# Matmul operands cut from 128 zero-padded partitions to the 3 and 12 that hold data, in a graph-network kernel

## The diff under test

The encode weights `w_rows` and the features `feat` become 12 partitions high, `b_rows` and the ones that multiply it 3 partitions. The memsets that cleared the rest go, and the count of one semaphore follows.

```diff
-                V.memset(keep["ones_p"][:], 1.0)
+                V.memset(keep["ones3"][:], 1.0)
...
-                V.memset(keep["b_rows"][:], 0.0)
-                V.memset(keep["w_rows"][:], 0.0)
...
-                    PE.matmul(ps_qk[u][:], keep["ones_p"][:], keep["b_rows"][:, 0:2 * C], start=True, stop=False)
+                    PE.matmul(ps_qk[u][:], keep["ones3"][:], keep["b_rows"][:, 0:2 * C], start=True, stop=False)
...
-                    PE.matmul(ps_o[:, 0:C], keep["ones_p"][:], keep["b_rows"][:, 2 * C:3 * C], start=True, stop=False)
+                    PE.matmul(ps_o[:, 0:C], keep["ones3"][:], keep["b_rows"][:, 2 * C:3 * C], start=True, stop=False)
...
-        feat = s.sb("feat", [P, RP, 2, ED], BF16)
+        feat = s.sb("feat", [FR, RP, 2, ED], BF16)
...
-                V.memset(feat[:], 0.0).then_inc(cleared, 1)
-                dve.wait_ge(cleared, 1)
                 V.memset(feat[0:3], 1.0).then_inc(cleared, 1)
...
-                dve.wait_ge(cleared, 3)
+                dve.wait_ge(cleared, 2)
...
-                        dve.wait_ge(cleared, 3 + LAG)
+                        dve.wait_ge(cleared, 2 + LAG)
...
-w_rows=kit.sb("w_rows", [P, C], BF16)
+w_rows=kit.sb("w_rows", [3 + 3 * EP, C], BF16)
...
-ones_p=kit.sb("ones_p", [P, P], BF16), b_rows=kit.sb("b_rows", [P, 3 * C], BF16)
+ones3=kit.sb("ones3", [3, P], BF16), b_rows=kit.sb("b_rows", [3, 3 * C], BF16)
```

More of the change, by code:

```diff
@@ L2386, in build @@
         kit = Kit(nc, whole, "k_")
-        keep = dict(ident=kit.sb("ident", [P, P]), w_rows=kit.sb("w_rows", [P, C], BF16), iota_row=kit.sb("iota_row", [P, P]), iota_p=kit.sb("iota_p", [P, 1]))
+        keep = dict(ident=kit.sb("ident", [P, P]), w_rows=kit.sb("w_rows", [3 + 3 * EP, C], BF16), iota_row=kit.sb("iota_row", [P, P]), iota_p=kit.sb("iota_p", [P, 1]))
         with ExitStack() as part:
@@ L2390, in build @@
             keep.update(
-                x_all=kit.sb("x_all", [P, NT, C]), w_proj=kit.sb("w_proj", [P, 2, C]), ones_p=kit.sb("ones_p", [P, P], BF16),
-                b_rows=kit.sb("b_rows", [P, 3 * C], BF16), gq=kit.sb("gq", [P, 2, 4, P]), own_blk=kit.sb("own_blk", [P, 2, P]), lin_blk=kit.sb("lin_blk", [P, 2, P]),
+                x_all=kit.sb("x_all", [P, NT, C]), w_proj=kit.sb("w_proj", [P, 2, C]), ones3=kit.sb("ones3", [3, P], BF16),
+                b_rows=kit.sb("b_rows", [3, 3 * C], BF16), gq=kit.sb("gq", [P, 2, 4, P]), own_blk=kit.sb("own_blk", [P, 2, P]), lin_blk=kit.sb("lin_blk", [P, 2, P]),
                 den_blk=kit.sb("den_blk", [P, 2, P]), ls=kit.sb("ls", [P, 2]), v0=kit.sb("v0", [P, 2]))
```

## The computation

```python
xn = _layernorm(x)
x = x + gnn(xn, ...) + mix(xn[None], ...)[0]
x = x + ffn(_layernorm(x)[None], ...)[0]

# gnn, the part in which the change mostly acts (H=8 heads of D=32)
h = (x @ W.T).reshape(n, H, D)
h_src, h_dst = h[src], h[dst]
enc = relu(edge_attr @ edge_W.T + edge_b).reshape(-1, H, D)
alpha = einsum('ehd,hd->eh', h_src, a_src) + einsum('ehd,hd->eh', h_dst, a_dst) + sum(enc * h_dst, -1)
alpha = where(alpha >= 0, alpha, 0.2 * alpha)
attn = segment_softmax(alpha, dst)
out = segment_sum(h_src * attn[..., None], dst) + bias

# mix, the bias terms only
qkv = x @ Wqkv.T + bqkv
out = y_attention @ Wproj.T + bproj
```

## Baseline

| | before |
|---|---|
| median of 3 runs | 3948.9 us (3943.6 to 3955.1) |
| profiled execution | 3943.6 us, span 3941.8 us |
| TensorE matmul busy | 3559.5 us (90%) |
| VectorE busy | 2669.2 us (68%) |
| ScalarE busy | 2309.7 us (59%) |
| granted TensorE clock, mean | 0.951 |
| encode matmuls (L1657), 128*128, 512 columns | 904, 273.5 us busy, mean 385 ns |
| identity matmuls (L1704) | 790 |
| bias matmuls (L908 and L1230) | 49 and 49 |
| memsets of `feat` (L1828), `b_rows` (L598), `w_rows` (L599) | 912, 378 and 165 ns |

### Its profile

One profiled execution on the slowest core, in us unless ns is written; L12 is line 12 of the kernel. 1 busy time (PEld: TensorE's weight loads), 2 busy tenths in 40 slices (PEclk: granted clock), 3 DMA queues, 4 the chain that ended last, 5 costly groups with the idle time before them and its releaser, 6 DMA issues. The chain is left out here.

```text
span 3941.8 us, 80427 instructions
## 1 busy us (share of the span) xinstructions
PE 3559.5 (90%) x22765; PEld 1837.6 (47%) x22765; DVE 2669.2 (68%) x5473; ACT 2309.7 (59%) x6074; POOL 1789.7 (45%) x1859
## 2 busy tenths in 40 slices
PE   5599979987999999999999999998699999999999
PEld 4344423323444444444444444444366666666665
DVE  8399823338999999989999999998633233333333
ACT  4466546645778788878778777777333333333332
POOL 4177766656676666766667666665000000000000
PEclk8699989998999999999999999999769999999999
DMA  7667767767777788878777778776220000000000
GB/s 217 172 212 215 219 218 233 234 195 219 223 229 230 225 233 231 233 219 233 223 224 229 228 227 227 227 225 181 67 75 1 10 10 0 9 9 0 9 9 9
DMA packets 378173, 629.74 MB, mean 160 GB/s; under 512 B 83912, under 2 KB 245063, under 8 KB 377536
## 3 DMA queue, kind: packets, MB, share of 16 engines
q1 hardware_dynamic: 277266, 356.80, 28.6%
q0 software_dynamic: 93408, 257.23, 24.4%
q10 hardware_dynamic: 7104, 11.01, 0.8%
HBM read 520.59 MB, written 104.12 MB: 158 GB/s over the span
## 5 line engine op out<-in xcount | busy, mean ns | idle before, releaser
L1645 POOL DMA_INDIRECT s_rows<-scratch_src_rows,s_idx_w x1312 | 1265.6, 965 | 615.3 <-issue 373.6
L1855 DVE SCALAR_TENSOR_TENSOR s_enc<-s_enc,s_a_dst,s_ps_d 128x512 f32<-128x512 f32 x904 | 632.6, 741 | 79.2 <-PE s_ps_d L1672 70.5
L2303 DVE SCALAR_TENSOR_TENSOR kx_y_all<-e_ps_o,kx_gate,kx_y_all 128x256 f32 (+1 forms) x392 | 173.6, 480 | 685.2 <-PE e_ps_o L2358 685.2
L1938 DVE TENSOR_TENSOR s_rows<-s_rows,s_ps_x 128x1024 f32<-128x1024 f32 x452 | 546.1, 1208 | 11.5 <-ACT s_a_w L1781 10.4
L1750 ACT ACTIVATE s_enc<-s_ps_f 128x1024 f32<-128x1024 f32 x452 | 460.4, 1019 | 156.1 <-PE s_ps_f L1657 139.6
L1708 PE MATMUL s_ps_a<-s_rows,s_hot_e 128*64 128x264 f32 x3616 | 524.8, 413 | 3.0 <-DVE s_rows L1938 2.9
L1795 ACT ACTIVATE s_hot_e<-k_iota_row,s_rel_w 128x64 f32<-128x64 f32 x1808 | 480.6, 338 | 0.0
L2317 ACT ACTIVATE ke_sums<-e_ps,kx_b,kx_g 128x448 f32<-128x448 f32 x224 | 162.2, 724 | 513.8 <-PE e_ps L2337 513.8
L1704 PE MATMUL s_ps_a<-ke_sums,k_ident 128*128 x790 | 264.2, 417 | 108.6 <-DVE ke_sums L1931 70.8
L2337 PE MATMUL e_ps<-kx_xT,ke_sums 128*128 (+1 forms) x896 | 348.9, 543 | 6.2 <-PEq L180 6.2
L2358 PE MATMUL e_ps_o<-ke_sums 128*128 128x256 f32 x1568 | 347.6, 379 | 0.0
(11 more groups left out here) (283 smaller groups left out, 5132.6 us busy)
## 6 DMA issues: line engine op xcount, KB each, us to landing
s_table<-scratch_dst_parts SPq DMA_DIRECT2D x904, 96.0 KB
s_rows<-scratch_pre_rows SPq DMA_DIRECT2D x124, 528.0 KB
s_relb<-scratch_rel_rows SPq DMA_DIRECT2D x226, 256.0 KB
scratch_pre_rows<-n_rows SPq DMA_DIRECT2D x62, 528.0 KB
scratch_pre_rows<-m_rows SPq DMA_DIRECT2D x62, 528.0 KB
s_rows<-scratch_src_rows,s_idx_w POOLq DMA_INDIRECT x1312
s_feat<-scratch_step_parts SPq DMA_DIRECT2D x226, 54.0 KB
s_pen_w<-scratch_pen_rows SPq DMA_DIRECT2D x228, 48.1 KB
```

Of the source, the lines that this page charges most:

```text
L1645: pool.indirect_dma_start(out=rows[:, d % R, m, :], out_offset=None, in_=scr["src_table"], in_offset=bass.IndirectOffsetOnAxis(ap=idx_w[:, ...
L1855: V.scalar_tensor_tensor(out=enc[:, d % 2, c, :], in0=enc[:, d % 2, c, :], scalar=a_dst[:, c:c + 1], in1=ps_d[:, c, :], op0=ALU.add, op1=A ...
L1938: V.tensor_tensor(v, v, by.unsqueeze(3).to_broadcast([P, TD, H, HD]), ALU.mult).then_inc(weighed, 1)
```

## On the chip

The edit cost 1.2% of the run time.

The changed kernel takes 3997.0 us (median of 4 runs, 3996.3 to 3997.9) against 3951.9 us of the kernel before: ratio 1.0117, 95% interval 1.0100 to 1.0135, slower by 45 us. The profiled execution took 3997.7 us, with a span of 3995.8 us; the mean granted TensorE clock is 0.945, before 0.951. That of the kernel before (3943.6 us) was one of its faster ones, so the two traces differ by 54 us and not by 45.

A forecast was written before the change was run, and what follows sets the result against it. The prediction took TensorE to pace the edge stage. Encode shape changes +50 us, bias matmuls +10 us and removed clearing about -1.3 us gave +59 us: 4008 us, range 3965 to 4045.

The forecast's parts named there:

- Its prices: Edge stage, shape changes read from the earlier trace: 0.09 us into encode, 0.09 out, 0.10 at the fp32 pair behind.
- Fewer rows shorten nothing: Encode matmuls, edge stage: columns set how long a matmul streams, and the 512 columns stay, so no time is saved.
- 0.28 us per ordinary step: Edge stage: a step with encode between like shapes pays about 0.09 in, 0.09 out and 0.10 at the fp32 pair.
- Four steps of a window pay: Edge stage: four of eight steps pay 0.28 us each, 1.1 us per window, 63 us over 56.5 windows.
- The forecast's fifth: Edge stage: fifth step with encode between like shapes; it already waits over 1 us for VectorE, so is not counted.
- What is absorbed: Edge stage: TensorE idles 9%, so some of the 63 us should vanish, leaving 50 us.
- the steps with one change: Edge stage: the window's steps outside the five pay one shape change or none; nothing was added for them.
- The bias matmuls, 10 us: Two node stages: shape changes 49 times each, up to 0.2 us each, about half showing, 10 us.
- The removed clearing gives back 1.3 us: Removed memsets: the clearing no longer done gives back about 1.3 us.
- The clock: Edge stage: granted TensorE clock read as 0.98; the sum has no term for a change of it.
- The other side: Edge stage: VectorE, 93% busy, paces; TensorE's idle swallows the 1.1 us per window; 3947 us. Within 0.3%: chance 0.1.
- the encode matmuls (50 us: Edge stage: shape changes around the encode matmuls cost 63 us, taken as 50 us after absorption.

## Review

### Why the prediction was right, and where it missed

The prediction was 4008 us, range 3965 to 4045; measured were 3997 us, 45 us over the kernel before where 59 us were forecast. The main cause of the slowdown is the one it named: the narrow encode matmuls have another tile shape than the 128*128 matmuls on either side, and each step pays for going in and coming out. With the encode matmuls alone cut to 30 rows the kernel took 3994.3 us (ratio 1.0115), and with 65 rows, a number that keeps the shape, the full-speed window of eight steps stayed at 32.1 us, where every kernel whose encode matmuls change shape has 32.8 us. A second cause that the prediction didn't have, a lower granted clock, makes about a third of the 45 us, by a slope fitted over 30 runs of the kernel before. The forecast took the narrow tile for 12*128; it is 30*128. Its prices, read at an 8*128 pair, held for that shape too.

- **"Fewer rows shorten nothing": right.** The encode matmul takes 386 ns with 30 rows and 385 ns with 128. The Trainium skill, page "TensorE: Matmul & The Clock Gate", section "Why this matters for your kernels", says that a single 32-row matmul takes the time of a 128-row one; the trace agrees with this.
- **"0.28 us per ordinary step": right.** It was put together from a place where 8*128 matmuls already stood between 128*128 ones. The trace after has 0.54 for 0.45 us into the encode, 0.53 for 0.43 us out of it, and 0.65 for 0.54 us at the fp32 pair behind: 0.30 us. (Distances are from start to start.) The weight loads of the encoding and the identity, which had begun 0.11 and 0.21 us ahead of their matmuls, now begin with them. The Trainium skill, page "TensorEngine Tiling (Array Packing)", section "Key Properties", says that a change of the tiling mode drains the engine; loads that no longer start early and 0.1 us per change agree with it.
- **"Four steps of a window pay": right.** The lengths of the eight steps, from one 64*128 matmul to the next, are 3.20, 4.75, 3.35, 3.36, 3.80, 5.43, 3.88, 4.31 us in a full-speed window of the kernel before, and 3.19, 4.76, 3.65, 3.65, 4.10, 5.06, 3.80, 4.61 us in one after. Four pay 0.30 us, 1.2 us in all. The forecast's fifth, which already waited over 1 us for VectorE, pays nothing (4.75 and 4.76 us), as forecast.
- **What is absorbed: mis-sized.** The forecast let 13 us of 63 us vanish. The sixth step gives back 0.37 us: it is where TensorE had waited for the transfer of the edge features and for VectorE's ends, and it now comes later to the same wait. Over the steady part (1000 to 2700 us) the wait for the features fell from 30.3 us to 3.3 us. The seventh step gives back 0.08 us, and not by a wait, as TensorE waits for nothing in it. It holds the 8*128 pair behind the encoding: going in costs 0.10 us, but encode to 8*128 takes 0.08 us less and 8*128 to the identity pair 0.10 us less. The forecast had put the steps with one change at nothing. Together that is 0.45 us per window, 25 us in 56.5 windows. By the median windows the changes of shape cost 0.68 us per window at full clock (32.78 against 32.10 us), 38 us over the stage; by the timed runs at equal clock 28 us with the encode matmuls alone cut.
- **"The bias matmuls, 10 us": too large.** With them alone cut to 3 rows the kernel took 3954.3 us, ratio 1.000 (0.998 to 1.002). The key and value stage does end about 10 us later on TensorE with them (14 us in the changed kernel), but the next stage began with a wait of 24.9 us for a transfer, and that wait became 14.3 us (10.3 us in the changed kernel). The mix stage, which has the other 49, shows some of its cost: the first encode matmul started about 5 us later in the two kernels with narrow bias matmuls than in the six others, and at equal clock the ten runs with them alone keep about 6 us. The forecast had halved the cost without looking at what ends each stage.
- **"The removed clearing gives back 1.3 us": not shown.** No run removed the memsets alone. Their 1.5 us (0.912, 0.378 and 0.165 us) are less than the runs scatter.
- **The clock: missed.** The sum held the granted clock at 0.98. Encoding with fewer rows lowers it even without a change of shape: with 65 rows the whole kernel's clock was 0.940 instead of 0.950, and the kernel took 3980.5 us (ratio 1.0067) though every distance between matmuls at full clock stayed. In the changed kernel 30 of 52 windows lost their clock for a while, before 21 of 54, and such a window is about 1.5 us longer. (A window is eight steps of the edge stage.) The mean window exceeds the full-speed median by 0.91 us after and by 0.62 us before; the difference times 56.5 is 16 us. Over 30 runs of the kernel before the time fell by 30 us for each 0.01 of clock; by that slope it is 14 us.
- **The other side** was that VectorE, 93% busy, paces the stage and TensorE's idle swallows all. The waits of the sixth step swallowed what that step pays and 0.37 of the 1.2 us. In the steps that pay, TensorE had no wait at all before.

By the traces, 38 us of shape and 16 us of clock make the 54 us between the two spans; by the timed runs, 31 us at equal clock (28 us of them with the encode matmuls alone cut) and 14 us of clock make the 45 us. Each of these is known to a few us. So two terms of the sum were too large, the encode matmuls (50 us, measured 28 to 38) and the bias matmuls (10 us, measured some 3 to 6), and the clock, which the sum didn't have, put 14 to 16 us back. The total was closer than its parts, and that was luck.

What stays open is why fewer rows lower the clock. With only one of the two encode matmuls cut, and the changes of shape left in, the clock didn't fall: 0.960 with the second cut (0.950 in the runs beside it) and 0.952 with the first (0.952 beside it), against 0.945 with both. So with the second alone cut the kernel took 3944.4 us, ratio 0.998, though its full-speed windows are 32.8 us long as well. TensorE's waits between 1000 and 2700 us are 150 us before and 147 to 150 us with 97 or 65 rows, but 105 to 110 us in the kernels whose encode matmuls change shape. Shorter waits may be what lifts the clock there and fewer rows what presses it down. The waits alone don't explain it, as they are the same before and with 65 rows, and neither part explains why the first and the second half differ. Only the number of rows was tried by itself. The Trainium skill, page "TensorE: Matmul & The Clock Gate", section "What's actually happening", says that the gate follows how busy the engine has been; waits of 1.03 and 0.44 us followed by half speed from 1531 us on, in the trace with 65 rows, agree with it.

### What to carry to other kernels

Before trimming zero rows from a matmul's operands, look at the tile shapes of its neighbours in the stream: with the columns kept, fewer rows saved nothing here (386 against 385 ns), and a lone narrow tile between full ones cost 0.1 us in, 0.1 us out and 0.1 us more at the fp32 pair behind, with weight loads that no longer ran ahead. Multiply such a cost by the steps in which TensorE doesn't wait, and check what ends each stage before any share of it is counted. Where a kernel's runs scatter by half a per cent, set time against granted clock first; here the time went with the clock over the scatter (correlation -0.91), and about a third of the change did.

### What the runs showed of the hardware that was not expected

- Fewer rows at the same shape, columns and starts lowered the granted clock: 0.950 with 128 rows in two matmuls per step of about 4 us, 0.944 with 97 (0.952 in the runs beside it), 0.940 with 65, for ratios of 1.0055 and 1.0067. The rows left out held zeros.
- The same kernel ran at clocks between 0.946 and 0.957, and over 30 runs its time fell by 30 us for each 0.01.
- Cutting the second encode matmul alone kept the clock at 1.00 in 50 of 53 windows, and the kernel ended no slower (0.998) in spite of 0.29 us more per ordinary step.
- 30*128 and 8*128 matmuls follow each other without the 0.1 us: encode to the 8*128 pair took 0.44 us with 30 rows, 0.52 us with 128, and 8*128 to the 128*128 identity pair took 0.23 us instead of 0.34 us behind it.
